# Moving silu, the down products and the attention's tail steps around a softmax

## What was changed

The order of the products changes: the last rounds of the softmax make gate and up products of tile 4 in place of the down products of tiles 0 and 1, which now follow the gate and up products of tiles 5 and 6. silu of tiles 0 and 1, their h and its parts move from ahead of the softmax to behind it; exp's table is loaded ahead of two earlier drains. Two pairs in the softmax, and the first gate and up products of tile 5, go from ScalarE to VectorE. Normalising, transposing and splitting the attention's output move to earlier places in the step behind the softmax, and the buffers of the parts that GpSimd adds are assigned by a table.

```diff
--- before.py
+++ after.py
@@ -73,23 +73,29 @@
 WARM = 80
 
 
+FIRST_Y = 4
+
+
 def ffn_items():
 
-    def gate_up(u):
-        return [(kind, 2 * u + b, g) for b in range(2) for g in range(HT) for kind in "gu"]
+    def gate_up(*tiles):
+        return [(kind, tile, g) for tile in tiles for g in range(HT) for kind in "gu"]
 
     def down(tile):
         return [("y", tile, j) for j in range(HT)]
 
     steps = []
     for u in range(PAIRS):
-        gu = gate_up(u)
+        gu = gate_up(2 * u, 2 * u + 1)
         if u == 0:
             steps.append(gu)
         elif u == 1:
-            steps.append(gu + down(0) + down(1))
+            steps.append(gu + gate_up(FIRST_Y))
         elif u == 2:
-            steps.append(gu)
+            steps.append(gate_up(FIRST_Y + 1, FIRST_Y + 2) + down(0) + down(1))
+        elif u == 3:
+            gu = gate_up(FIRST_Y + 3)
+            steps.append(gu[:4] + down(2) + gu[4:] + down(3))
         else:
 
             ys = down(2 * u - 4) + down(2 * u - 3)
@@ -108,9 +114,9 @@
 FFN_ITEMS = [item for step in FFN_STEPS for item in step]
 
 APART_Y = (9, 10, 11, 12)
-FIRST_Y = 4
 EARLY = FIRST_Y * HT
 POOL_ADDS = (0, 1, 2, 4, 5)
+PARTS_AT = {0: 0, 1: 1, 2: 2, 4: 3, 5: 2}
 AHEAD = EARLY + HT
 MAIN = 2
 
@@ -120,6 +126,8 @@
     kind, tile, at = item
     if kind == "y":
         return tile == OT - 1 or (tile in APART_Y and at < 2)
+    if tile == FIRST_Y + 1 and at == 0:
+        return True
     return 0 < at < (HT - 1 if tile in POOL_ADDS else HT)
 
 
@@ -399,7 +407,7 @@
                     pool.wait_ge(*drained((kind, tile, HT - 2)))
                     nc.gpsimd.tensor_tensor(dst[:, tile // 2 % G_RING, tile % 2, :],
                                             dst[:, tile // 2 % G_RING, tile % 2, :],
-                                            y_part[:, tile % Y_RING, n, :], ALU.add
+                                            y_part[:, PARTS_AT[tile], n, :], ALU.add
                                             ).then_inc(s["gu_added"], 1)
 
             normalise_group(0)
@@ -423,23 +431,17 @@
             split_k(4)
             add_gate_up(1)
             add_gate_up(2)
-            for kp in range(KP):
-
-                if kp == 2:
-                    h_lo(0)
-
-
+            h_lo(0)
+            add_gate_up(FIRST_Y)
+            h_lo(1)
+            add_gate_up(FIRST_Y + 1)
             add_y(0)
             add_y(1)
-            for u in range(MAIN, len(FFN_STEPS)):
-                if u == MAIN:
-                    add_gate_up(FIRST_Y)
+            for u in range(MAIN + 1, len(FFN_STEPS)):
                 if u < PAIRS:
                     h_lo(u - 1)
-                if u == MAIN:
-                    add_gate_up(FIRST_Y + 1)
                 for tile in (2 * u - 4, 2 * u - 3):
-                    if u > MAIN and not drained_by_vector(("y", tile, HT - 1)):
+                    if not drained_by_vector(("y", tile, HT - 1)):
                         add_y(tile)
 
             pool.wait_ge(s["residual_landed"], 16)
@@ -513,14 +515,15 @@
                 if kind == "y":
                     if tile >= Y_RING:
                         act.wait_ge(s["y_added"], tile - Y_RING + 1)
-                    if tile in POOL_ADDS:
-                        act.wait_ge(s["gu_added"], both_added(tile))
+                    for added in POOL_ADDS:
+                        if PARTS_AT[added] == tile:
+                            act.wait_ge(s["gu_added"], both_added(added))
                     dst, scale = y_part[:, tile % Y_RING, at, :], down_dq[:, at, tile:tile + 1]
                 elif added_by_pool(item):
-                    if tile >= Y_RING:
-                        act.wait_ge(s["y_added"], tile - Y_RING + 1)
-                    dst, scale = ((y_part[:, tile % Y_RING, 0, :], gate_dq) if kind == "g" else
-                                  (y_part[:, tile % Y_RING, 1, :], up_dq))
+                    if tile == FIRST_Y + 1:
+                        act.wait_ge(s["gu_added"], both_added(2))
+                    dst, scale = ((y_part[:, PARTS_AT[tile], 0, :], gate_dq) if kind == "g" else
+                                  (y_part[:, PARTS_AT[tile], 1, :], up_dq))
                     scale = scale[:, tile, at:at + 1]
                 else:
                     if tile // 2 >= G_RING:
@@ -538,7 +541,7 @@
                     act.wait_ge(s["gu_added"], both_added(2 * u + 1))
                 else:
                     act.wait_ge(*drained(("g", 2 * u + 1, HT - 1)))
-                if u:
+                if u > 1:
                     act.wait_ge(s["h_ready"], u)
                 if u == 1:
                     act.wait_ge(*drained(early(AHEAD - 1)[1]))
@@ -591,13 +594,11 @@
                 store_v(c - 1)
                 store_k_hi(c)
             store_k32(NG - 1)
+            nc.scalar.activation(act_warm[:], ident[:, 0:1], ACT.Exp)
             drain_early(7)
             drain_early(8)
-            silu(0)
-            nc.scalar.activation(act_warm[:], ident[:, 0:1], ACT.Exp)
             store_v(NG - 1)
             drain_early(11)
-            h_hi(0)
             drain_early(12)
 
 
@@ -609,14 +610,16 @@
                                      ).then_inc(s["p_hi_ready"], 1)
                 nc.scalar.activation(scores_of(kp), scores_of(kp), ACT.Exp, scale=exp_scale[:, 0:1]
                                      ).then_inc(s["exp_done"], 1)
-                if kp >= KP - 3:
-                    drain_early(EARLY + kp - (KP - 3))
                 if kp == 5:
+                    drain_early(EARLY)
                     act.wait_ge(s["wo_fit_ready"], 1)
                     nc.scalar.activation(wo16[:, 0, :], wo32[:], ACT.Copy, scale=fit[:, 3:4]
                                          ).then_inc(s["wo_hi_ready"], 1)
 
+            silu(0)
             drain_early(AHEAD - 1)
+            silu(1)
+            h_hi(0)
 
             def o_hi():
 
@@ -649,17 +652,17 @@
 
             for u in range(MAIN, len(FFN_STEPS)):
                 for n, item in enumerate(i for i in FFN_STEPS[u] if not drained_by_vector(i)):
-                    if n == 2 and u < PAIRS:
+                    if n == 2 and MAIN < u < PAIRS:
                         silu(u - 1)
-                    if n == 6 and u < PAIRS:
+                    if n == (2 if u == MAIN else 6) and u < PAIRS:
                         h_hi(u - 1)
+                    if u == MAIN and n == 4:
+                        o_hi()
                     if n == 8 and u == u_last:
                         last_silu(0)
                     if n == 2 and u == u_last + 1:
                         last_h_hi(1)
                     drain(item)
-                if u == MAIN:
-                    o_hi()
                 if u == u_last:
                     last_h_hi(0)
                     store_attention(0)
@@ -766,9 +769,15 @@
                         else:
                             dve.wait_ge(s["y_added"], tile)
                 else:
-                    dve.wait_ge(*drained((kind, tile, at - 1)))
+                    if at:
+                        dve.wait_ge(*drained((kind, tile, at - 1)))
                     dst = (g32 if kind == "g" else u32)[:, tile // 2 % G_RING, tile % 2, :]
                     scale = (gate_dq if kind == "g" else up_dq)[:, tile, at:at + 1]
+                    if at == 0:
+                        nc.vector.tensor_scalar(dst, ffn_out(item), scale, None, ALU.mult
+                                                ).then_inc(s["dve_drained"], 1)
+                        return
+
                 nc.vector.scalar_tensor_tensor(dst, ffn_out(item), scale, dst, ALU.mult, ALU.add
                                                ).then_inc(s["dve_drained"], 1)
 
@@ -897,11 +906,12 @@
 
             accumulate_early(9)
             accumulate_early(10)
-            make_h(0)
             split_v(4)
             for kp in range(KP):
                 if kp < 3:
                     accumulate_early(13 + kp)
+                if kp > KP - 3:
+                    accumulate_early(EARLY + kp - (KP - 3))
                 dve.wait_ge(s["p_hi_ready"], kp + 1)
                 dve.wait_ge(s["exp_done"], kp + 1)
                 nc.vector.tensor_tensor(p16[:, kp % P_RING, 1], scores_of(kp),
@@ -955,11 +965,13 @@
 
             for u in range(MAIN, len(FFN_STEPS)):
                 for n, item in enumerate(i for i in FFN_STEPS[u] if drained_by_vector(i)):
-                    if u == MAIN and n == 5:
+                    if u == MAIN and n == 2:
+                        make_h(0)
+                    if u == MAIN and n == 4:
                         normalise_o()
                     if n == (4 if u == MAIN else 3) and u < PAIRS:
                         make_h(u - 1)
-                    if u == MAIN + 1 and n == 0:
+                    if u == MAIN and n == 8:
                         split_o()
                     if u == u_last and n == 9:
                         make_last_h(0)
@@ -1095,14 +1107,15 @@
```

(7 more changed lines are left out.)

## What the kernel has to compute

```python
xn = layernorm(x)                                    # x: 1 x 2048 x 512
qkv = xn @ Wqkv + bqkv                               # one head, d = 128
attn = softmax(q @ k.T / sqrt(128)) @ v
s = attn @ Wo + bo
# int4 weights with a scale per 128 inputs; 1792 inner columns
g = silu((silu(xn @ Wg.T) * (xn @ Wu.T)) @ Wd.T)
out = x + s * g
```

## Where the time went without the edit

| | |
|---|---|
| median of 3 runs | 120.56 us |
| the profiled execution | 120.89 us, span of its slowest core 119.1 us |
| PE busy | 97.5 us (82%) |
| VectorE busy | 88.6 us (74%) |
| ScalarE busy | 81.8 us (69%) |
| GpSimd busy | 71.4 us (60%) |
| GpSimd busy between 65 and 70 us | 0.00 of 5 us |
| GpSimd busy between 90 and 95 us | 5.00 of 5 us |
| granted clock of TensorE, 45 to 110 us | 1.00 |

### Its profile

The page is one execution under the profiler, slowest core; times in us unless marked ns, Lnnn a source line. Parts: engine busy times, 40 slices in busy tenths (PEclk is TensorE's granted clock), DMA queues, the critical chain, the costliest instruction groups (busy, mean ns, idle before and its releaser), DMA issues.

```text
span 119.1 us, 2752 instructions; the slowest of 8 cores (117.6 to 119.1 us)
## 1 busy us (share of the span) xinstructions
PE 97.5 (82%) x954; PEld 80.8 (68%) x954; DVE 88.6 (74%) x221; ACT 81.8 (69%) x170; POOL 71.4 (60%) x80
## 2 busy tenths in 40 slices
PE   6960699797899999999968899997999999986400
PEld 6950588696389499589846798975887868663300
DVE  0008799999798785679659844569889898999891
ACT  3000457686477487358999689997989898969650
POOL 7003659999919508034080002988099999999882
PEclk9999557999999999999999999999999999999975
DMA  1999999999999999999300000000000000000005
GB/s 40 179 250 267 297 367 213 209 208 216 192 157 175 161 172 195 169 144 169 65 0 0 6 0 0 0 6 3 0 0 0 0 8 0 0 0 0 6 3 176
DMA packets 6286, 12.07 MB, mean 101 GB/s; under 512 B 256, under 2 KB 2944, under 8 KB 6144
## 3 DMA queue, kind: packets, MB, share of 16 engines
q0 software_dynamic: 2224, 5.51, 29.6%
q1 hardware_dynamic: 3088, 5.24, 15.1%
q10 hardware_dynamic: 960, 1.14, 4.1%
HBM read 16.87 MB, written 0.52 MB: 146 GB/s over the span
## 4 chain that ended last, share of the span: by engine, by line
PE 35%; DVE 23%; ACT 15%; issue 10%; DMA 7%; POOL 5%; POOLq 1%; DVEq 0%; ACTq 0%
PE bank L1123 16%; DMA x_rows<-x 7%; PE bank L1033 7%; DVE bn L696 6%; PE bank L1060 4%; PE bank L997 4%; ACT y_part L530 4%; DVE u L772 3%; DVE xnT L721 3%; ACT L545 2%; ACT p L608 2%; ACT bank L610 2%; DVE g L772 2%; DVE ysum_apart L772 1%; PE bank L1219 1%
## 5 line engine op out<-in xcount | busy, mean ns | idle before, releaser
L386 POOL TENSOR_TENSOR ysum<-ysum,y_part 128x1024 f32<-128x1024 f32 (+1 forms) x13 | 27.0, 2076 | 12.2 <-ACT y_part L530 11.2
L1123 PE MATMUL bank<-xnT,gate_up 128*128 128x256 f16 x224 | 30.7, 272 | 2.0 <-DVE u L772 0.8
L1123 PEld LDWEIGHTS bank<-xnT,gate_up 128*128 128x128 f16 x224 | 20.6, 97 | 7.1 <-DVE u L772 2.0
L772 DVE SCALAR_TENSOR_TENSOR g<-bank,gate_dq,g 128x256 f32<-128x256 f32 x37 | 17.7, 477 | 7.8 <-PE bank L1123 4.6
L530 ACT ACTIVATE y_part<-bank,down_dq 128x256 f32<-128x256 f32 x44 | 18.1, 490 | 2.4 <-PE bank L1123 2.4
L772 DVE SCALAR_TENSOR_TENSOR u<-bank,up_dq,u 128x256 f32<-128x256 f32 x37 | 17.5, 473 | 0.0
L1123 PE MATMUL bank<-h,down 128*128 128x256 f16 x112 | 16.0, 272 | 1.6 <-DVE ysum_apart L756 0.5
L696 DVE BATCH_NORM_STATS2 bn<-x_rows 128x6 f32<-128x512 f32 x16 | 10.0, 676 | 8.8 <-DMA x_rows<-x 8.8
L997 PE MATMUL bank<-ident,x_rows 128*128 128x128 f32 x64 | 10.1, 306 | 5.8 <-POOL x_rows L327 5.0
L1033 PE MATMUL bank<-xnT,wqkv 128*128 128x256 f16 (+1 forms) x72 | 12.7, 326 | 1.3 <-POOL wqkv L342 0.8
L1123 PEld LDWEIGHTS bank<-h,down 128*128 128x128 f16 x112 | 10.4, 97 | 4.6 <-DVE u L772 1.6
(11 more groups left out here) (122 smaller groups left out, 179.7 us busy)
## 6 DMA issues: line engine op xcount, KB each, us to landing
x_rows<-x SPq DMA_DIRECT2D x3, 1024.0 KB, 18.3
gate_up<-gate_up_q POOLq DMA_DIRECT2D x1, 2560.0 KB, 31.5
down<-down_q POOLq DMA_DIRECT2D x1, 1792.0 KB, 33.3
x_rows<-x SPq DMA_DIRECT2D x2, 512.0 KB, 9.8
gate_up<-gate_up_q POOLq DMA_DIRECT2D x1, 1024.0 KB, 19.7
wqkv<-wqkv ACTq DMA_DIRECT2D x1, 768.0 KB, 10.1
x_res<-xT SPq DMA_DIRECT2D x1, 512.0 KB, 25.5
wo<-wo SPq DMA_DIRECT2D x1, 256.0 KB, 21.1
```

The source lines that it names most:

```text
L386: nc.gpsimd.tensor_tensor(ysum[:, js[0]:], ysum[:, js[0]:], y_part[:, tile % Y_RING, js[0]:], ALU.add).then_inc(s["y_added"], 1)
L772: nc.vector.scalar_tensor_tensor(dst, ffn_out(item), scale, dst, ALU.mult, ALU.add).then_inc(s["dve_drained"], 1)
L1123: last = nc.tensor.matmul(ffn_out(item), w, moving, start=(part == 0), stop=(part == 1))
```

## A guess before measuring

The prediction took the softmax's entrance, TensorE's pace in its rounds and then GpSimd's unbroken stretch as successive limits; 120.56 + 0.5 - 0.3 gave about 120.8 us, range 119.7 to 121.8 us.

## Timing with the edit

New time over old: 1.0156, so slower.

The kernel after takes 122.44 us (median of 6 runs, 121.88 to 122.83) against 120.59 us for the kernel before in the same number of runs; the ratio is 1.0156, with a 95% interval of 1.0129 to 1.0183. That is slower, as forecast, but above the stated range, which ended at 121.8 us.

The account below looks back on a forecast made before the run.

Parts of the forecast that it names:

- slack at the end: End of GpSimd's chain: of the 0.2 to 0.8 us added to it, some 0.3 us were to fit in there.
- the softmax starts 1.3 us earlier: Entrance of the softmax: without silu and one table load of 1.28 us, first exp at 60.1 us instead of 61.42.
- GpSimd sets the beat behind the softmax: Behind the softmax: GpSimd idles 2.76 us until 86.30 us, then adds and subtracts back to back until 112.02 us.
- the additions of tiles 0 and 1 fill the time won: GpSimd behind the softmax: two additions of 4.85 us wait for tile 0, drained about 81.6 us, and end at 86.5 us.
- h 2 would come 0.2 to 0.8 us later: GpSimd behind the softmax: h 2, behind more ScalarE work, at 86.5 to 87.1 us against 86.30 us.
- the term of 0.5 us: Addition to the kernel's 120.56 us in the sum, for GpSimd's chain lengthened by 0.2 to 0.8 us.
- The tail steps of the attention: Behind the softmax: tile 0's additions wait, on ScalarE, for the transposed attention output, at about 79.5 us instead of 81.25.

## Looking back

### Why the prediction was wrong in size and right in direction

The kernel after took 122.44 us, 1.85 us over the kernel before; the forecast was 120.8 us, at most 121.8. It was the sum of two terms: 0.5 us because h 2 comes later on GpSimd, less 0.3 us of slack at the end. (h 2 is silu(gate) * up of tiles 4 and 5. ScalarE makes the silu, VectorE the product, ScalarE its high part and GpSimd its low part; behind that GpSimd adds the down products of the tiles to the sum.) Slower by over 0.2% had a chance of 0.43, so the direction was close to an even choice.

**The main cause** is the new order of the products behind the softmax, which makes h 2 late and leaves GpSimd no slack. silu 2, its input, was done at 83.89 us, hardly later than before counted from one common event (31.88 against 31.81 us), but VectorE multiplied h 2 only at 86.00 us, because its program drains tile 7's third gate product first, and TensorE makes that one behind the projection with Wo and a block of down products. With h 2 alone moved ahead of that drain the kernel took 121.41 us, 0.94 us over the kernel before instead of 1.85. GpSimd works without a pause from h 2 to the end, so its backlog carries the delay to the end: with its addition of tile 2 cut to one column for each down product, 2.1 us less work and most of that tile missing from the output, the kernel after fell to 121.35 us, 0.88 us over the kernel before, while the kernel before with the same cut stayed where it was (120.55 against 120.47 us). With both edits it took 120.79 us, 0.32 us over. No run put the order of the products back by itself; that it is what makes the gate product late is read from the traces.

**That the softmax starts 1.3 us earlier** was right. Counted on one core from the start of GpSimd's last split of k, which lies ahead of all that the change touches (called the common start here), the first exp moved from 9.02 to 7.77 us, 1.25 us. The reckoning took one table load out of the entrance, and the traces show that two left it, 1.28 us each, with a silu. What is left is set by TensorE, as the forecast said: ScalarE's last drains ahead of the first exp waited 1.93 and 0.25 us for its products. So the 1.25 us are not the price of a load, near as the two numbers lie. With silu, h 0 and the two loads put back ahead of the softmax the kernel took 123.32 us, 2.83 us over the kernel before, so the gain is real: about 1.0 us. The Trainium skill, page "ScalarE: Activation LUTs", section "What ACT_TABLE_LOAD costs", gives a load of about 1283 ns, which this trace agrees with, and a drain of about 1380 ns besides for every switch. The trace does not show that one (it is not a drain of products, as the word is used here): behind the softmax the load starts at 72.61 us, 0.02 us after the last exp has ended, and silu starts at 73.90 us, right behind it. The measurement decides.

**That GpSimd sets the beat behind the softmax** was right of the kernel after and not of the kernel before. There 2.1 us less of its work changed nothing, as it then waited 1.31 and 0.93 us for ScalarE: the other engines kept the same pace.

**That the additions of tiles 0 and 1 fill the time won** was right. They were forecast to start at 81.6 us and to end at 86.5 us; they started at 81.57 us and took 4.84 us. The reason given for the start was not: GpSimd did not wait for the drains of tile 0 behind the attention's transposed output, it was still adding the gate and up parts of tile 5. With the attention's tail steps put back, those additions started at the same time from the common start (29.57 against 29.56 us).

**That h 2 would come 0.2 to 0.8 us later** was the step that failed. From the common start it came 1.52 us later on GpSimd, so the term of 0.5 us was sized 1.0 us too small. The delay was looked for behind ScalarE's extra work and GpSimd's backlog; neither held it. The term that was left out is the wait of VectorE, 1.59 us, for a product that stands late in TensorE's new order, ahead of h 2 in VectorE's fixed program. GpSimd stood idle for 1.01 us just ahead of h 2, where the forecast allowed 0 to 0.6 us.

**That 0.3 us of the delay would fit into the slack at the end** was about right for GpSimd: h 2 came 1.52 us later and GpSimd's first final product, its first step of out = x + s * g, 1.11 us later (62.62 against 61.51 us), so 0.41 us fitted. But the span's end moved 1.34 us. The last 0.2 us are open: from the first final product to the span's end it is 5.2 us in the kernel before and 5.4 us in every kernel made from the kernel after. VectorE's join of the two sums took 1.62 us in place of 0.85 us, over GpSimd's unbroken additions, but it does not account for them, as with the cut addition it took 0.69 us and the 5.4 us stayed. The timelines of the kernel after and of the kernel after with the cut:

```profile
111.84 1.62 DVE L948 TENSOR_TENSOR ysum<-ysum,ysum_apart 128x512 f32<-128x512 f32 x1 [0.46 <-POOL ysum L394]
```

```profile
111.64 0.69 DVE L949 TENSOR_TENSOR ysum<-ysum,ysum_apart 128x512 f32<-128x512 f32 x1 [0.47 <-POOL ysum L395]
```

The Trainium skill, page "SBUF — State Buffer", section "SBUF: two separate sides", says that a VectorE operation with two inputs in SBUF and a GpSimd operation that reads SBUF exclude each other from a shared pair of ports. The join has both inputs in SBUF, and the traces agree in kind: with the join at 1.62 us it lay over GpSimd's back-to-back additions, and with the join at 0.69 us GpSimd's addition beside it was the longer one, 1.72 us against 1.51 us beside the join of 0.85 us in the kernel before. No run took the join by itself.

**The tail steps of the attention** (normalising, transposing and splitting its output) were named as one thing that tile 0's drains wait for. They are no cause of the loss: put back alone, with the new order kept, they made the kernel 2.58 us slower than the kernel before, as TensorE then waited 1.62 us for the output's low part.

**Where the 1.25 us of the entrance went** is settled in part. silu 2 ended at nearly the same time from the common start as before, so by then the work put back on ScalarE had used it up. With h 2 early and GpSimd relieved of 2.1 us of additions the trace kept 0.34 us of it, and VectorE still idled in the stretch in which ScalarE drains whole blocks of down products. Weaving the down products of tiles 2 and 3 between the others brought 0.50 us more in the trace, but the intervals of the measured ratios to the kernel before (0.9981 to 1.0025 with the weaving, 1.0009 to 1.0062 without) overlap. And a rest stays open: the measured time exceeds the longest core's span by 1.86 us before and by 2.25 us or more in every kernel made from the kernel after, so 0.4 to 0.7 us of the loss lie outside the spans, and no run isolated them. The forecast had no term for them.

### What to carry to other kernels

When the order of one engine's products changes, go through every program that waits for them by position: a step placed "at the third item" keeps its number but not its time, and one step behind a late product (here h 2, 2.1 us after its input was ready) can cost what the whole change won. Before giving back work to a stretch in which an engine never pauses, ask how much that engine can take; the same 2.1 us on GpSimd were worth 1.0 us in one order and nothing in the other. Parts of one reordering can lean on each other: two of them, put back alone, made the kernel slower still, by about 0.7 us and by 1.0 us, though the whole was a loss. And a start that comes when forecast does not prove the wait named for it; look at what the engine did just before.

### What the runs showed of the hardware that was not expected

A join of sums on VectorE (128x512) took 0.69, 0.85, 1.09 (with h 2 early) or 1.62 us, with different additions of GpSimd beside it. And the measured time moved by 0.4 to 0.7 us more than the longest core's span between the kernel before and all that were made from the kernel after (2752 instructions before, 2750 after); what lies there was not found.
